# Second cross-attention: the normalisation on ScalarE, the sums of the exponentials halved twice on Pool, VectorE's slot reordered

**Profiler page.** How to read it: one execution, slowest core, us unless ns; L and a number is a source line. 1 busy time by engine, 2 the same in 40 slices (tenths; PEclk the granted TensorE clock), 3 DMA queues, 4 the chain that set the end, 5 groups by cost and what they waited for, 6 DMA issues and landing times. The chain is left out here.

```text
span 1551.7 us, 30254 instructions
## 1 busy us (share of the span) xinstructions
PE 1213.8 (78%) x8231; PEld 946.6 (61%) x8231; DVE 1018.9 (66%) x2627; ACT 757.1 (49%) x1817; POOL 776.7 (50%) x831
## 2 busy tenths in 40 slices
PE   5789999999899966800059766676999999998997
PEld 3566666666666655800059633445788878776885
DVE  7987788877778748398977798776333333332338
ACT  4677787777777721376745222210333333333331
POOL 4788888888888834400036232001354544554540
PEclk9999999999999975555579775658999999999999
DMA  7343344433444334550000001304569788999977
GB/s 244 106 141 111 119 138 131 148 114 108 139 137 135 105 116 170 200 192 0 0 1 0 0 0 68 121 5 191 159 112 265 150 230 251 262 257 285 272 169 271
DMA packets 92025, 218.05 MB, mean 141 GB/s; under 512 B 15200, under 2 KB 15456, under 8 KB 87328
## 3 DMA queue, kind: packets, MB, share of 16 engines
q1 hardware_dynamic: 73440, 172.17, 32.3%
q0 software_dynamic: 18496, 44.78, 14.6%
HBM read 125.29 MB, written 91.62 MB: 140 GB/s over the span
## 5 line engine op out<-in xcount | busy, mean ns | idle before, releaser
L1657 POOL DMA_INDIRECT xg<-normed,token_of x79 | 77.6, 983 | 240.8 <-DVEq L2083 115.0
L2101 DVE TENSOR_TENSOR xt_lo<-bank,xt_hi 128x512 fp32r<-128x512 f32 x89 | 61.5, 691 | 176.5 <-ACT xt_hi L1908 176.5
L1664 POOL DMA_INDIRECT routed<-out_sb,comb x79 | 125.4, 1588 | 77.5 <-DMA routed<-out_sb,comb 55.7
L1774 PE MATMUL bank<-ring_hi,xt_hi 128*128 (+1 forms) x356 | 150.1, 421 | 13.9 <-SPq L1594 11.6
L1774 PE MATMUL bank<-ring_hi,xt_lo 128*128 (+1 forms) x356 | 142.1, 399 | 0.0
L1774 PE MATMUL bank<-ring_lo,xt_hi 128*128 (+1 forms) x356 | 141.4, 397 | 0.0
L684 DVE TENSOR_REDUCE nmax<-bank 128x1 f32<-128x512 f32 x128 | 88.0, 687 | 74.6 <-PE bank L425 73.9
L588 POOL TENSOR_TENSOR halves<-eq 128x256 f32<-128x256 f32 x128 | 105.9, 827 | 58.8 <-ACT eq L547 58.7
L1890 ACT ACTIVATE silu<-bank 128x256 f32<-128x256 f32 x95 | 36.5, 384 | 201.6 <-PE bank L1774 201.4
L598 POOL TENSOR_TENSOR pq_sb<-eq,rq 128x512 f32<-128x512 f32 x128 | 133.5, 1043 | 0.0
L1214 PE MATMUL bank<-pre,y 128*128 128x128 f32 x128 | 17.9, 286 | 142.2 <-DVE y L1273 142.2
(11 more groups left out here) (346 smaller groups left out, 3597.8 us busy)
## 6 DMA issues: line engine op xcount, KB each, us to landing
ring_hi<-w_hi SPq DMA_DIRECT2D x18, 1536.0 KB, 8.1
ring_lo<-w_lo SPq DMA_DIRECT2D x18, 1536.0 KB, 12.9
w_hi<-piece_hi SPq DMA_DIRECT2D x80, 256.0 KB, 2.1
w_lo<-piece_lo SPq DMA_DIRECT2D x80, 256.0 KB, 2.4
piece<-in_wgu SPq DMA_DIRECT2D x64, 256.0 KB, 3.6
routed<-zeros SPq DMA_DIRECT2D x34, 256.0 KB, 3.0
comb<-routed SPq DMA_DIRECT2D x32, 256.0 KB, 4.6
ct<-in_ctx_kv SPq DMA_DIRECT2D x16, 256.0 KB, 3.6
```

Source lines behind the costliest of these rows:

```text
L1657: G.indirect_dma_start(xg[:, j % 4, :], None, normed, bass.IndirectOffsetOnAxis(index, 0)).then_inc(xg_loaded[j % 4], 16)
L1664: G.indirect_dma_start(routed[a % 2], bass.IndirectOffsetOnAxis(row_to[:, a:a + 1], 0), out_sb[:, a % 3, :], None, compute_op=ALU.add).the ...
L1774: last = nc.tensor.matmul(gu_bank[n % 2][:, :].rearrange("p (r m i) -> p r m i", r=1, m=2), v[:, c, :], w[:, :, :, c, :], start=(c == 0 an ...
```

**Old kernel.**

| quantity | value |
|---|---|
| median of three runs | 1553.97 us (1549.82 to 1556.13) |
| time of the profiled execution | 1553.49 us |
| its span | 1551.7 us |
| busy over the span: TensorE, VectorE, ScalarE, Pool | 78%, 66%, 49%, 50% |
| the stage: first normalisation to last update of x | 878.0 to 957.1 us |
| busy in 910 to 920 us: TensorE, VectorE, ScalarE, Pool | 6.60, 9.91, 3.08, 2.87 us |
| granted TensorE clock in 880-890, 890-900, 900-910, 910-920, 930-940, 946-956 us | 0.50, 0.78, 0.74, 0.84, 0.66, 0.50 |
| normalisation on VectorE (L1391), min / median / max | 447 / 487 / 1351 ns |
| multiplication on Pool (L1378), copy of the keys-values on Pool (L1373) | mean 1131, 336 ns |
| sum of 128 elements per partition on VectorE in the first cross-attention (L700) | median 276 ns |

**Reference program.**

```python
# x: (32, 64, 512), ctx: (32, 64, 512); each stage adds to x
x = x + tanh(g_xattn[0]) * L0_xattn(layernorm(x), ctx, ...)
x = x + tanh(g_ffn[0])   * L0_ffn(layernorm(x), ...)
x = x + tanh(g_xattn[1]) * L1_xattn(layernorm(x), ctx, ctx)     # the stage of this change
x = x + tanh(g_ffn[1])   * L1_ffn(layernorm(x), ...)            # routed experts

def layernorm(x, eps=1e-05):                  # over the last axis, 512
    return (x - mean) / sqrt(var + eps)

def L1_xattn(q, k, v):                        # 8 heads of 8 channels
    qh = q.transpose(0, 2, 1).reshape(B, N, 8, 8)
    kh, vh = ...                              # the same from k, v
    qh = softmax(qh, axis=3)                  # over groups of 8 channels
    kvs = einsum("bnhd,bnhe->bhde", softmax(kh, axis=1), vh)
    out = einsum("bnhd,bhde->bnhe", qh, kvs)
    return out.transpose(0, 2, 3, 1).reshape(B, C, N)
```

**Patch.** ScalarE computes the normalised tile as rstd * x + offset, with offset = -mean * rstd made for all 16 tiles by one VectorE instruction at the start. Pool adds the two halves of each group of eight exponentials (512 to 256 elements per partition), then the halves of those (to 128), and VectorE sums the remaining pairs. VectorE's slot now starts with that sum (lag 2), and the aggregation of the row statistics moves to the slot after that of the update, so the depth of the pipeline is five instead of four. `Again` lets three semaphores of the first cross-attention be counted further.

```diff
+            offset = rc("offset", [P, T])
+            half_sums, quarter_sums = rc("half_sums", [P, 2, NG, DH1 // 2]), rc("quarter_sums", [P, 2, NG, DH1 // 4])
...
+            offset_ready, halved, quartered = Again(mt_done, 1), Again(ct_done, T), Again(ct_copied, T)
-            DEPTH = 4
+            DEPTH = 5
...
 # ScalarE
+                    at_least(act, offset_ready, 1)
+
+                    def norm(k, place):
+                        at_least(act, y_trn, k - 1)
+                        nc.scalar.activation(y2c[:, place, :], at(x_all, k), ACT.Identity, bias=at(offset, k),
+                                             scale=at(rstd, k)).then_inc(y_rdy, 1)
...
-                    staged(nc.scalar, ((copy, 3), (exps, 1)), DEPTH)
+                    staged(nc.scalar, ((norm, 0), (copy, 3), (exps, 1)), DEPTH)
...
 # Pool
+                    def halve(k, place):
+                        at_least(pool, exp_rdy, k + 1)
+                        at_least(pool, quartered, k - 1)
+                        e = grouped(e2[:, place, :])
+                        nc.gpsimd.tensor_tensor(half_sums[:, place, :, :], e[:, :, 0:DH1 // 2], e[:, :, DH1 // 2:DH1],
+                                                ALU.add).then_inc(halved.semaphore, 1)
+
+                    def quarter(k, place):
+                        at_least(pool, halved, k + 1)
+                        at_least(pool, rcp_rdy, k - 1)
+                        h = half_sums[:, place, :, :]
+                        nc.gpsimd.tensor_tensor(quarter_sums[:, place, :, :], h[:, :, 0:DH1 // 4], h[:, :, DH1 // 4:DH1 // 2],
+                                                ALU.add).then_inc(quartered.semaphore, 1)
...
-                    staged(nc.gpsimd, ((probs, 2), (keys_values, 2)), DEPTH)
+                    staged(nc.gpsimd, ((probs, 2), (halve, 1), (quarter, 1), (keys_values, 2)), DEPTH)
...
 # VectorE
-                    def norm(k, place):
-                        at_least(dve, y_trn, k - 1)
-                        V.tensor_scalar(y2c[:, place, :], at(x_all, k), at(mv, k, slice(0, 1)), at(rstd, k),
-                                        ALU.subtract, ALU.mult).then_inc(y_rdy, 1)
+                    V.scalar_tensor_tensor(out=offset[:, :], in0=mv[:, :, 0], scalar=-1.0, in1=rstd[:, :],
+                                           op0=ALU.mult, op1=ALU.mult).then_inc(offset_ready.semaphore, 1)
...
                     def sums_(k, place):
-                        at_least(dve, exp_rdy, k + 1)
-                        totals.append(own.mark(V.reduce_sum(su2[:, place, :], grouped(e2[:, place, :]), axis=AX)))
+                        at_least(dve, quartered, k + 1)
+                        totals.append(own.mark(V.reduce_sum(su2[:, place, :], quarter_sums[:, place, :, :], axis=AX)))
...
-                    staged(nc.vector, ((norm, 0), (update, 4), (row_maxima, 1), (rows.first, 4), (shift, 1),
-                                       (rows.second, 4), (sums_, 2), (rows.third, 4), (inverse, 2)),
+                    staged(nc.vector, ((sums_, 2), (row_maxima, 1), (inverse, 2), (shift, 1), (update, 4), (rows.second, 5),
+                                       (rows.first, 4), (rows.third, 5)),
                            DEPTH, own, 2 * 3)
```

More of the change, by code:

```diff
@@ L46, in link, with __init__ @@
         self.wait()
+class Again:
+    def __init__(self, semaphore, counted):
+        self.semaphore, self.counted = semaphore, counted
 def flamingo_program(nc, x, ctx_kv, wq, wk, wv, wo, bo, rms_gain, gates, w24, base24, sig_gate, w_branch,
@@ L183, in at_least @@
             if not isinstance(value, int) or value > 0:
-                engine.wait_ge(semaphore, value)
+                if isinstance(semaphore, Again):
+                    engine.wait_ge(semaphore.semaphore, semaphore.counted + value)
+                else:
+                    engine.wait_ge(semaphore, value)
         def rsqrt(own, v, y, a, b):
```

**Outcome.** Faster: a run takes 0.5% less time than it did.

The changed kernel takes 1544.28 us (median of 9 runs, 1540.22 to 1548.03). The kernel before takes 1550.97 us (median of 9 runs, 1545.95 to 1558.78). The ratio is 0.995 with a 95% interval of 0.9933 to 0.9968, a gain of 5.0 to 10.4 us, 7.8 us in the middle. The profiled execution of the changed kernel took 1540.22 us, its span is 1538.4 us.

What follows compares the result with a forecast made beforehand. Prediction: a once-per-slot ring through VectorE, ScalarE and Pool, about 4.0 us, bounds the second cross-attention; 6 us gained over fifteen distances, some 1 us lost filling, so 5 us less: 1549 us, 1544 to 1554 us 8 times in 10.

Steps and rivals of the forecast that it cites:

- VectorE sets the pace before the change: Second cross-attention: VectorE is busy 9.91 of 10 us, TensorE 6.6, Pool 2.9; updates of x begin 4.46 us apart.
- the new ring: Last sum, maxima, reciprocal, shift, exponentials and Pool's two sums, back to the last sum once per slot: about 4.0 us.
- VectorE alone could go at about 3.4 us: VectorE's own pace per tile after 1.07 us less work, which the wait for Pool would keep it from reaching.
- the fifteen distances between tiles: Distances between the sixteen updates of x: from 4.46 to about 4.05 us each, a gain of 6 us.
- The filling of the pipeline: Start of the stage: some 1 us more, from two Pool sums and a second tile's maxima before the first reciprocal.
- The drain: End of the stage, after the steady slots: predicted not to change.
- The sum of 5 us less: Whole kernel: 6 us gained in the distances, some 1 us lost in filling, the rest unchanged; 0.3% of the whole.
- The greatest chance, 0.81: Chance that the kernel's time moves within 0.5%; faster by over 0.5% got 0.15, slower by over 0.5% got 0.04.
- TensorE as a near second limit: Same stage, lower clock: transposes back 1.2, copy 0.65, product 2.07 give a floor of 3.9 us per tile.
- The way to the slower side: Strongest opposing case: the ring comes to 4.9 us and the kernel ends at 1561 us; no chance of its own.
- VectorE and Pool slow each other: First reason for the 4.9 us ring: mutual slowing as when the normalisation took 1.35 us.
- the loop's turns add to the ring: Second, alternative reason for the 4.9 us ring: turns of the loop lengthen it.

**Why the prediction had the mechanism right and the gain too small.**

The main cause of the measured gain: VectorE set the pace of the second cross-attention with 4.59 us per tile in the steady part (one reciprocal of group sums to the next), the change took more than 1 us of work per tile off it, and the pace fell to 3.98 us, where a ring of waits over three engines holds it. The stage became 8.4 us shorter (86.5 to 78.1 us), and the kernel 0.5% faster (0.3 to 0.7%).

- That VectorE sets the pace before the change: right. With the normalisation moved to ScalarE and VectorE's steps in the new order, but no sums on Pool, VectorE was busy 9.82 of 10 us at 3.76 us per tile, and the kernel took 1536.26 us against 1550.94 us of the kernel before.
- That after the change the new ring sets it, not VectorE's work: right, and shown. The ring is last sum, maxima, reciprocal, shift, exponentials, two sums on Pool, and again the last sum of the next slot. With the sum and the reciprocal moved to the end of VectorE's slot and nothing else touched, the pace went from 3.98 to 3.45 us, the stage from 78.1 to 70.3 us (0.7 us of that at its end, where the granted clock was higher), and the kernel to 1532.99 us. The forecast that VectorE alone could go at about 3.4 us is nearly met by this run. The granted clock from 900 to 935 us was 1.00 in both, so it has no part in this.
- What the ring gives over the fifteen distances between tiles: this is the step that failed, in size. The prediction added the ring up to 4.0 us, took 4.05 us for all fifteen distances, and so expected a gain of 6 us; they gave 67.07 - 58.52 = 8.55 us, 3.90 us each. Of the 2.2 us between 15 x 4.05 and 58.52 us, about 1.0 us is the step from the sum of 3.98 up to 4.05 us, 0.6 us are the six distances outside the hardware loop, which are 3.87 us, and 0.6 us is the last one of 3.39 us, which has no maxima step in its slot. The rest of the 2.55 us by which 8.55 us exceed 6 us is rounding and the count by updates (66.9 us before) instead of reciprocals (67.07 us). In the loop the ring was 3.99 us, as it was added up, but partly by luck: from the exponentials to Pool it took 0.78 instead of 0.65 us, and the shift with 0.66 instead of 0.71 us and the second halving with its wait with 0.44 instead of 0.5 us made up for it. Between updates of x, which the prediction counted, the same gain is hidden in a longer fill, since the first update now waits for a whole ring in each slot ahead of it and stands later in its slot: it starts 18.2 instead of 14.4 us into the stage, and the fifteen distances shrink from 66.9 to 54.7 us.
- The filling of the pipeline, predicted at 1 us more: the first reciprocal comes 0.85 us later. Right.
- The drain, from the last reciprocal to the end of the stage, predicted unchanged: it became 0.73 us shorter, with a granted clock of 0.66 instead of 0.50 between the last reciprocal and the last update. In five other kernels, at 1.00, this stretch took 4.26 or 4.27 us, against 4.95 us after the change and 5.68 us before.
- The sum of 5 us less therefore should have been 8.4 us less: the distances lacked 2.55 us, the drain 0.73 us and the fill 0.15 us. The forecast of 1549 us stood on a kernel before of 1553.97 us, the median of three runs; over more runs it is 1550.97 us. Of the 4.7 us between 1549 and the measured 1544.28 us, 3.0 us are that median; the other 1.7 us are the gain between the medians, 6.7 us instead of 5. The measured time lies inside the stated 1544 to 1554 us by only 0.3 us. The greatest chance, 0.81, was given to a move below 0.5%, while the middle of the interval is at 0.5%.
- TensorE as a near second limit of 3.9 us at the lower clock: it did not hold the pace. In the changed kernel the first two distances, at a granted clock of 0.53, were 3.87 us each, like the next four at 1.00. Nor did the clock stay low. From 900 to 935 us it was 0.76 in the kernel before and 1.00 after the change:

```profile
900.00:935.00 35.00, 22.50 (x72) 10.63 (x72) 34.63 (x70) 9.20 (x16) 11.12 (x16) 0.76 0.00 0
```

```profile
900.00:935.00 35.00, 20.96 (x90) 10.22 (x90) 29.91 (x72) 17.40 (x27) 21.77 (x36) 1.00 0.00 0
```

  (The stretch and its length, then busy us and instructions of TensorE, its weight loads, VectorE, ScalarE and Pool, then the granted clock, before and after.) The clock is not the cause of the faster pace either: with the copy of the keys-values put ahead of Pool's second sum, the clock in this stretch was 0.80, close to before, and the pace was 4.05 us.
- The way to the slower side had two reasons. That VectorE and Pool slow each other did not happen, as nothing that is left on VectorE became longer (maxima 681 ns in the mean after 680, shift 632 after 675, last sum 286 ns beside the 276 ns of sums of that size in the first cross-attention). It was alive in the kernel before: its normalisation took 0.45 us in one slot and 1.35 us in the next. That the loop's turns add to the ring did happen, with 0.12 us per slot (3.87 to 3.99 us), far from the 4.9 us of that case.

What each part is worth follows from the runs, to about 1 us, as the clock at the end of the stage differs between them. Moving the normalisation alone (in the new order of VectorE's slot) gives 12.6 us of stage, moving the sums alone, with the sum last, gives 9.4 us, both with the sum last 16.3 us, but both as they were made only 8.4 us. With the sum first in VectorE's slot, the Pool sums cost 4.1 us where the normalisation was already away. What was not tried is the normalisation moved with the old order of VectorE's slot, and the new order with no work moved. An order in which the normalisation never starts behind Pool's multiplication could by itself save about half of 1.35 - 0.45 us per tile, an estimate from the kernel before, so a part of what is put down to the moved normalisation may be had by order alone. What the early place of the sum costs without the Pool sums is open as well.

**What to carry to other kernels.**

Work moved off the busiest engine pays only until the next limit, and that can be a ring of waits through engines that are each far from full. Add up, from start to start, the steps from an instruction round to itself one slot later, outside a hardware loop and in it. Hand work to a helper engine with a whole slot to do it, by placing the instruction that takes the result late in its slot: here that order alone was worth 0.53 us per tile, as much as the Pool sums gave (4.59 to 4.07 us).

**What the runs showed of the hardware.**

- A VectorE `tensor_scalar` from 128x512 to 128x512 fp32 in on-chip memory takes 0.53 to 0.54 us with Pool idle, 0.45 us in most slots in which it starts 0.16 to 0.25 us ahead of a Pool multiplication, and 1.32 to 1.35 us when it starts 0.01 to 0.04 us behind one (0.98 us when it starts 0.38 us behind). Then it ends about 0.3 us after the Pool instruction, which takes 1.07 us. Where the normalisation starts first, it is the multiplication that gets longer, 1.13 to 1.29 us. The Trainium skill, page "SBUF — State Buffer", section "Who interferes with whom", says that `tensor_scalar` in its two-port mode takes the port pair shared with GpSimd, and that whichever of the two issues first keeps it for its whole instruction while the other fully blocks. The trace agrees for this instruction: the 0.8 to 0.9 us added are not far from the 1.03 to 1.06 us that the Pool instruction still had to run. For starts very close together the order of the recorded starts did not decide: with sum and normalisation first in the slot, the normalisation started 0.01 to 0.08 us ahead of Pool's second sum and still took 0.69 to 0.76 us, to 0.28 us after that sum. By the same section `tensor_reduce` never contends on trn2, and here too the trace agrees: the last sum took 285 to 288 ns in the changed kernel, beside Pool's copy, and the same 285 to 288 ns where that copy had been put ahead and Pool was idle.
- The same normalisation costs 0.80 us on ScalarE, with scale and bias given per partition from memory, against 0.60 us for a plain copy of the same size out of the accumulation banks and 0.63 us for the exponentials.
- Pool's sums on pieces of four and two elements take 0.73 us for 256 results per partition and 0.40 us for 128; they stand 0.81 and 0.44 us in the ring with their waits.
